# A decoder block with two attentions interleaved: the order of two exponentials on ScalarE

### Which function is being tuned?

```python
x = layernorm(x + attn1(x))         # differential attention: 32 heads of 8, 8 KV heads, causal, a1 - lam * a2
x = layernorm(x + attn2(x, ctx))    # softmax(energy) of ctx, 256 x 256
h = x + attention3(rmsnorm(x))      # 16 heads of 128, 4 KV heads, rope, causal softmax
x = layernorm(x + h + moe(rmsnorm(h)))   # 8 experts, top 2
# x is 4 x 256 x 256: four batch elements, called b below
```

### What does the change do?

In rounds 1 to 7 of a mixed stage, the list had `scores` ("s3" and "e3") whole ahead of the first attention's "sTb". Now "s3" keeps its place, and "e3" comes behind "sTb". Round 0 and the last round are as they were.

```diff
         elif g < G1:
-            order += transposed + values3 + later[:1] + (f_(b, ("mx", 1)) if g == 3 else []) + scores + later[1:2] + f_(b, ("sTb", g)) + later[2:3] + values + later[3:]
+            order += transposed + values3 + later[:1] + (f_(b, ("mx", 1)) if g == 3 else []) + scores[:1] + later[1:2] + f_(b, ("sTb", g)) + scores[1:] + later[2:3] + values + later[3:]
```

### What does the profiler show before the change?

One profiled execution on the slowest core, in us unless ns is written; L12 is line 12 of the kernel. 1 busy time (PEld: TensorE's weight loads), 2 busy tenths in 40 slices (PEclk: granted clock), 3 DMA queues, 4 the chain that ended last, 5 costly groups with the idle time before them and its releaser, 6 DMA issues.

```text
span 859.8 us, 12919 instructions
## 1 busy us (share of the span) xinstructions
PE 748.1 (87%) x4738; PEld 499.0 (58%) x4738; DVE 485.8 (57%) x1116; ACT 347.1 (40%) x711; POOL 275.9 (32%) x284
## 2 busy tenths in 40 slices
PE   9778888987878999978799988798889959999995
PEld 4434323344633556845445577587777726888884
DVE  7688765547575545776574434556752176744412
ACT  4375344523415563313456612345561071323321
POOL 2210000017342233307622323457652133533221
PEclk9989999998989999989899999889999869999998
DMA  9920003300000000000000000600021701111104
GB/s 239 236 63 3 8 3 150 98 1 26 7 3 1 3 2 2 13 1 25 3 1 4 2 1 0 221 26 1 0 79 69 245 25 50 54 53 56 38 32 152
DMA packets 31261, 42.86 MB, mean 50 GB/s; under 512 B 3744, under 2 KB 22944, under 8 KB 30944
## 3 DMA queue, kind: packets, MB, share of 16 engines
q1 hardware_dynamic: 28080, 33.51, 13.4%
q0 software_dynamic: 2976, 8.17, 3.0%
q10 hardware_dynamic: 144, 0.36, 0.1%
HBM read 27.00 MB, written 14.63 MB: 48 GB/s over the span
## 4 chain that ended last, share of the span: by engine, by line
PE 61%; DVE 21%; ACT 6%; issue 4%; POOL 4%; DMA 2%; SPq 2%; DVEq 0%; ACTq 0%; POOLq 0%
DVE negmX L1245 5%; PE psK L1129 5%; PE psK L1021 3%; PE psA L863 3%; PE psS L1112 2%; PE psS L1111 2%; PE psS L1110 2%; PE psS L807 2%; PE psK L959 2%; PE psS L804 2%; DVE negmY L1245 2%; PE psK L1003 2%; PE psS L959 2%; PE psS L739 2%; PE psS L1021 2%
## 5 line engine op out<-in xcount | busy, mean ns | idle before, releaser
L1245 DVE TENSOR_REDUCE negmX<-psS 128x4 f32<-128x1024 f32 (+1 forms) x62 | 74.6, 1220 | 23.3 <-PE psS L807 22.5
L1681 ACT ACTIVATE PTX<-psS 128x1024 f32<-128x1024 f32 x66 | 66.4, 1038 | 28.1 <-PE psS L837 25.1
L1905 POOL TENSOR_TENSOR rc3Y<-sm3Y,neg 128x4 f32<-128x4 f32 x24 | 24.3, 1013 | 134.5 <-ACT P3Y L1761 128.7
L1761 ACT ACTIVATE P3Y<-psK,mx3Y 128x128 f32<-128x128 f32 x96 | 39.1, 420 | 69.8 <-DVE mx3Y L1425 69.8
L1897 POOL TENSOR_TENSOR rbY<-rbY,rope3s 128x512 f32<-128x512 f32 x30 | 38.5, 1284 | 72.7 <-ACT rbY L1749 72.6
L1885 POOL TENSOR_TENSOR rstd<-var,neghalf 128x2 f32<-128x2 f32 x8 | 5.7, 707 | 144.0 <-DVE var L1313 143.9
L1594 DVE TENSOR_TENSOR hid<-sil,psS 128x512 f32<-128x512 f32 x23 | 15.8, 686 | 51.5 <-PE psS L1112 51.5
L1932 POOL DMA_INDIRECT xg<-xs_dram,gidx x23 | 26.7, 1161 | 54.8 <-DVE xel L1574 50.1
L1129 PE MATMUL psK<-ew,hT 128*128 x184 | 43.5, 380 | 0.8 <-ACT hT L1807 0.8
L1901 POOL TENSOR_TENSOR QK3Y<-raY,rbY 128x512 f32<-128x512 f32 x30 | 40.0, 1334 | 7.3 <-DVE raY L1408 3.3
L959 PE MATMUL psK<-nTY,wq 128*128 128x256 f32 x144 | 37.4, 410 | 4.3 <-DVE raY L1408 4.3
(11 more groups left out here) (499 smaller groups left out, 1933.7 us busy)
## 6 DMA issues: line engine op xcount, KB each, us to landing
ew<-in_e SPq DMA_DIRECT2D x24, 512.0 KB, 7.6
xs_dram<-zrow SPq DMA_DIRECT2D x1, 8256.0 KB, 41.3
wq<-in_w3q SPq DMA_DIRECT2D x1, 2048.0 KB, 9.7
wo<-in_w3o SPq DMA_DIRECT2D x1, 2048.0 KB, 8.1
yg<-y_dram SPq DMA_DIRECT2D x8, 256.0 KB, 4.4
out<-acc SPq DMA_DIRECT2D x8, 128.0 KB, 1.7
xTsX<-in_xT SPq DMA_DIRECT2D x3, 256.0 KB, 4.5
xsX<-in_x SPq DMA_DIRECT2D x3, 256.0 KB, 2.6
```

Of the source, the lines that this page charges most:

```text
L1245: empty(v.tensor_reduce(fr(b).negm[:, half, t, :, s, j:j + pairs], two(banks.of(name)).rearrange("p (a j k) -> p a j k", a=2, j=pairs), AX ...
L1681: empty(a_.activation(F.PT[:, (3 * g + c) % PTN, :], two(banks.of(name)), ACT.Exp, scale=HD1 ** -0.5), name)
L1761: ins = a_.activation(S.P3[:, i, a, lo:hi], scores[:, lo:hi], ACT.Exp, bias=S.mx3[:, i, 2 * t + k:2 * t + k + 1], accum_out=S.sm3[:, i, 2 ...
```

### How fast was the old version?

| | |
|---|---|
| median of 3 runs | 863.56 us (860.6 to 865.17) |
| the profiled execution | 862.75 us, span 859.8 us |
| busy share of the span | TensorE 87%, VectorE 57%, ScalarE 40%, GpSimd 32% |
| granted TensorE clock, mean | 0.948 |
| normalisations of the first mixed stage start at (GpSimd) | 303.75, 311.91, 320.08, 328.25 us |
| chain that ended last, by engine | TensorE 61%, VectorE 21%, ScalarE 6% |

### Faster or slower?

The edit cost 0.65% of the run time.

| | before | after |
|---|---|---|
| median | 861.44 us (20 runs) | 867.59 us (20 runs) |
| ratio, 95% interval | | 1.0065 (1.0046 to 1.0084) |
| span of the profiled execution | 859.8 us | 867.0 us |
| one round without maxima | 8.17 us | 8.73 us |
| first mixed stage | 69.58 us | 72.53 us |

The ratio makes 0.0065 x 861.4 = 5.6 us. A stage is here the time from the first start of L850 (TensorE's third scores of round 0) to the start of the last six transposes of probabilities (L991). The two stages grew by 2.95 and 2.57 us, 5.5 us together: nearly all of that lies in them. The spans of the two profiled executions differ by 7.2 us; 1.7 us of that lies outside the stages, and the runs of one kernel are themselves spread over 8 to 10 us.

A forecast was written before the change was run, and what follows sets the result against it. TensorE bounds rounds 3 to 7, busy 31.75 of 33.00 us. Two stages at 2.2 us plus 0.45 make 4.85 us; less a tenth, 863.6 + 4.4 = 868.0 us, range 864.0 to 871.5.

The forecast's parts named there:

- 863.6 + 4.4: Whole kernel: base 863.6 us plus 4.4 us, the 4.85 us sum with a tenth allowed as absorbed, giving 868.0 us.
- a late release of PSUM banks: Rounds 3 to 7, L991: exponentials move 0.66 us, the second bank frees at about 320.55, the last three transposes slip 0.5 us.
- The slip of one round: Rounds without maxima: last three transposes slip by 0.5 us, the restart of TensorE's queue by about 0.65 us.
- The first bank: First of two banks the L991 transposes take: free near 319.05 before the change; only the second was forecast late.
- 0.45 for round 3: First stage, round 3: the DMA wait there is only 0.2 us, so 0.45 us of slip is counted once.
- The tenth taken off for later waits: Whole kernel: a tenth of the 4.85 us sum is absorbed by later waits, leaving 4.4 us.
- Rounds 1 and 2 have maxima between, and the transposes come late enough: Rounds 1 and 2 of both mixed stages: no cost was added to the sum for them.
- A wait for a DMA after round 3: Round 3: a DMA wait, 1.1 us in the second stage, hides the slip there; only 0.2 us in the first.
- the wait of 0.4 us for the third exponential: After round 7: TensorE's 0.4 us wait for it is saved, so round 7 costs 0.65 - 0.4 = 0.25 us.
- The rival by which an earlier third exponential frees its banks sooner: Maxima rounds: banks or next values product released sooner, about 862 us; no separate chance, faster by over 0.5% had 0.06.

### Why the prediction hit the time, and what it missed

The change gives ScalarE the first attention's third exponential ahead of the third attention's four. It made the kernel 0.65% slower (1.0046 to 1.0084; 861.44 to 867.59 us, or 5.6 us by the ratio). The forecast was 868.0 us, slower, as 863.6 + 4.4.

- **The main cause was foreseen: a late release of PSUM banks to the engine that bounds the stage.** The transposes of the previous round's probabilities write the two banks that this round's exponentials empty. The third exponential holds ScalarE for 1.02 us, though the maxima for the others are ready 0.17 us after it starts; the last of the four ends after the transposes want the bank, and these, one group of six before, run as three and three with a wait between. TensorE's list of waits has a new entry, 1.3 us in five waits in the first mixed stage, and each round without maxima grew from 8.17 to 8.73 us. With the new order in rounds 3 to 7 alone the kernel was 0.38% slower (1.0011 to 1.0064), 3.7 us in the stages (0.4 us less than these rounds cost in the changed kernel, as TensorE waited less for DMAs in that run); with the third exponential cut to 128 of 1024 columns in those rounds, in the new order, the wait was gone, a round took 8.07 to 8.17 us, and the kernel was not slower (ratio 0.9988, 0.9962 to 1.0014).
- **The slip of one round was set too high.** Forecast was 0.65 us: 0.5 because the second of the two banks comes free late, and 0.15 for the restart of TensorE. Measured is 0.56. The exponentials moved by 0.71 us where 0.66 was expected; from the start of the first attention's transposes to the next round's scores TensorE lost 0.66 us (1.24 to 1.90), of which 0.10 came back behind those scores. The first bank, which the forecast took to be free in time, was late as well: the weight loads of the first three transposes waited 0.20 us for it. For the rounds from 3 on the forecast added up 2.2 us in each stage and 0.45 for round 3, that is 4.85; in the changed kernel they cost 4.1 (2.24 and 1.85).
- **The tenth taken off for later waits did not show.** The forecast let a tenth of its sum be absorbed; the whole growth of the stages, 5.5 us, is the 5.6 us of the ratio within its interval (4.0 to 7.2 us).
- **The step that failed is "Rounds 1 and 2 have maxima between, and the transposes come late enough".** It put the cost of these rounds at nothing; they cost 0.7 us in each stage. The transposes did come late enough, but something else did not. In round 2 the exponentials came about 1.4 us later against TensorE's work, as the third scores stand behind a maximum there, and with them GpSimd's normalisation. Its second product (1.04 us) then met VectorE's two small differences (128x32, both inputs in SBUF), which took 1.17 us in place of 0.29; the last maximum came later, and TensorE waited 1.32 us in place of 0.60 for the banks of round 3's second scores, in both stages. With the new order in rounds 1 and 2 alone the same 0.7 us came in each stage, though the whole time did not show them (0.999, 0.9963 to 1.0017), so how much of it reaches the end is open. With the old order and GpSimd delayed by 1.1 us in round 2, the differences took 0.76 us and the round was longer by 0.55 and 0.56 us in the two stages.
- **That 868.0 is so near to 867.59 is luck.** The late rounds cost 0.8 us less than the 4.85 summed, the early ones 1.4 us more than nothing, and the tenth taken off was not absorbed, so the forecast growth of 4.4 us was about 1 us short of the 5.5 of the stages. Its base, the median of three runs (863.56 us), was 2 us above that of the 20 (861.44), which made up for it. What was right is the sign and the mechanism of the greater part.
- **The hedges.** A wait for a DMA after round 3, 1.1 us in the second stage before, was to hide the slip of that round. It did: in the changed kernel the round took 9.28 us in the second stage, as before, and 8.72 in place of 8.34 in the first, where the wait was 0.2 us. After round 7 the wait of 0.4 us for the third exponential went away, as said. The rival by which an earlier third exponential frees its banks sooner in the rounds with maxima brought nothing: the first two of them kept their 7.83 and 11.07 us, and the third grew. TensorE's longest waits there are for VectorE's maxima, up to 0.8 us before, and not for these banks.

The Trainium skill, SBUF — State Buffer, section "Who interferes with whom", says that a VectorE instruction with two SBUF inputs contends with a GpSimd instruction that reads SBUF, and that whoever comes second waits for the whole of the other. The traces agree for the products: the differences ended at 287.51 us, the GpSimd product at 287.47. They do not agree for GpSimd's reciprocal (128x4 values, 1.01 us), which reads SBUF too: in the changed kernel's later rounds the same differences took their 0.29 us in the midst of it.

### What carries over to other kernels?

When two streams share an in-order engine, ask of each of its instructions not when its result is read but when the banks that it empties are wanted by the engine that bounds the stage; the result may have a whole round to spare and the bank 0.2 us. A change that moves work by a microsecond on an engine with much idle time also moves what follows on a third engine, so look at what that will stand beside. Effects below 0.3% are read from the trace; the medians of whole runs spread too far for them. Set round beside round there and not only stage beside stage: the issuing of six DMAs, which none of the edits touched, moved a stage by 0.3 to 0.5 us from one run to another.

### What did the runs show of the hardware that was not expected?

- A VectorE pair of differences on 128x32 values went from 0.29 to 1.17 us when a GpSimd product of 1.04 us ran beside it; GpSimd's product kept its 1.04 us. With GpSimd already running, a VectorE product on 128x16 took 0.43 us in place of 0.17 and ended with it.
- Not every GpSimd instruction does that. Its reciprocal of 128x4 values ran for 1.01 us with the same pair of differences wholly inside, and the pair kept its 0.29 us; in the changed kernel:

```profile
322.57 1.01 POOL L1905 TENSOR_TENSOR rc3Y<-sm3Y,neg 128x4 f32<-128x4 f32 x1 [6.03 <-ACT P3Y L1761]
322.62 0.29 DVE L1296 TENSOR_TENSOR att1X<-on 128x32 f32<-128x32 f32 x2
```

- SyncE took 3.66 to 4.21 us to issue the same six DMAs in the first stage and 4.26 to 4.62 us in the second, over the six kernels, and TensorE's wait for them moved with it.
- A wait in the middle of a group of six transposes cost more than the wait that TensorE's matmuls are given. The matmul record says 0.26 us a round, the round grew by 0.56, and the weight loads of the same transposes show 0.20 and 0.49 us. Weight loads of a round of the changed kernel, start, duration, idle time before:

```profile
321.68 0.31 PEld L991 LDWEIGHTS psK<-ident,P3Y 128*128 128x128 f32 x3 [0.20 <-ACT P3Y L1761]
322.48 0.31 PEld L991 LDWEIGHTS psK<-ident,P3Y 128*128 128x128 f32 x3 [0.49 <-ACT P3Y L1761]
```
